# Masked copy of the transposed score maxima: one VectorE product of 512 columns, or four ScalarE copies of 128

**Profile.** One profiled execution on the slowest core, in us unless ns is written; L12 is line 12 of the kernel. 1 busy time (PEld: TensorE's weight loads), 2 busy tenths in 40 slices (PEclk: granted clock), 3 DMA queues, 4 the chain that ended last, 5 costly groups with the idle time before them and its releaser, 6 DMA issues.

```text
span 452.0 us, 4855 instructions
## 1 busy us (share of the span) xinstructions
PE 338.6 (75%) x1736; PEld 168.9 (37%) x1736; DVE 295.7 (65%) x606; ACT 148.2 (33%) x215; POOL 89.0 (20%) x77
## 2 busy tenths in 40 slices
PE   4678988978678968676437846267668999999992
PEld 2333454555455343322103321015444444434440
DVE  1565688567746563988897499997666455734534
ACT  1342244422334244564411482212405323322221
POOL 5300002205000010026464005595000000000000
PEclk9686899868885999696755955555956999999998
DMA  8910000010201000000000000000000000000001
GB/s 270 433 44 1 2 0 1 13 37 0 25 1 16 7 2 0 0 0 1 0 0 1 1 1 0 0 0 1 1 1 1 0 1 0 0 1 0 1 0 46
DMA packets 12583, 10.32 MB, mean 23 GB/s; under 512 B 8848, under 2 KB 11024, under 8 KB 12432
## 3 DMA queue, kind: packets, MB, share of 16 engines
q1 hardware_dynamic: 12560, 10.01, 6.9%
HBM read 9.49 MB, written 0.52 MB: 22 GB/s over the span
## 4 chain that ended last, share of the span: by engine, by line
PE 50%; DVE 30%; issue 12%; ACT 5%; POOL 1%; DMA 1%; POOLq 0%; DVEq 0%; SPq 0%; ACTq 0%
DVE k_heads L1004 7%; PE psum L450 7%; DVE neg_max L799 6%; PE psum L588 5%; PE psum L634 5%; PE psum L626 5%; PE psum L602 4%; PE psum L651 4%; DVE k_heads L999 3%; PE psum L401 3%; PE psum L476 3%; PE psum L408 3%; PE psum L499 3%; DVE x_tok L846 2%; DVE stats L834 1%
## 5 line engine op out<-in xcount | busy, mean ns | idle before, releaser
L1221 POOL TENSOR_TENSOR rstd<-var_eps,half 128x4 f32<-128x4 f32 x14 | 14.2, 1012 | 269.7 <-DVE var_eps L839 269.7
L799 DVE TENSOR_REDUCE neg_max<-psum 128x8 f32<-128x1024 f32 x32 | 39.1, 1223 | 28.3 <-PE psum L450 28.3
L672 PE MATMUL psum<-bc_parts,sel_b 96*128 96x512 bf16 x64 | 28.3, 546 | 38.6 <-DVE q_heads L1012 24.7
L1132 ACT ACTIVATE silu<-psum 128x512 f32<-128x512 f32 x42 | 25.1, 598 | 87.4 <-PE psum L634 62.6
L965 DVE TENSOR_TENSOR hidden<-silu,psum 128x512 f32<-128x512 f32 x32 | 22.0, 687 | 36.9 <-ACT silu L1132 36.9
L588 PE MATMUL psum<-hidden,pack_moe 128*128 128x512 f32 x84 | 44.0, 605 | 2.6 <-DVE hidden L945 1.4
L1004 DVE TENSOR_TENSOR_SCAN k_heads<-decay,k_heads 128x1024 f32<-128x1024 f32 x16 | 37.3, 2330 | 0.7 <-ACT decay L1174 0.2
L626 PE MATMUL psum<-x_t,pack_moe 128*128 128x512 f32 x64 | 33.0, 597 | 0.8 <-ACT probs L1113 0.8
L1174 ACT ACTIVATE decay<-att_t,neg_a 128x508 f32<-128x508 f32 x32 | 21.0, 711 | 32.7 <-DVE k_heads L1004 32.4
L1232 POOL TENSOR_TENSOR x_res<-x_res,h_tok 128x512 f32<-128x512 f32 x14 | 30.8, 2200 | 1.1
L672 PEld LDWEIGHTS psum<-bc_parts,sel_b 96*128 96x128 bf16 x64 | 4.7, 108 | 60.7 <-DVE q_heads L1012 34.3
(11 more groups left out here) (188 smaller groups left out, 623.7 us busy)
## 6 DMA issues: line engine op xcount, KB each, us to landing
pack_moe<-in_pack_moe SPq DMA_DIRECT2D x1, 3076.0 KB, 17.5
ctx_sb<-in_ctx_t SPq DMA_DIRECT2D x2, 512.0 KB, 9.3
pack_moe<-in_pack_moe SPq DMA_DIRECT2D x1, 968.0 KB, 10.2
rows_sb<-in_rows SPq DMA_DIRECT2D x1, 896.0 KB, 7.3
x_tok<-in_x SPq DMA_DIRECT2D x2, 256.0 KB, 3.4
decay<-in_ik_row SPq DMA_DIRECT2D x1, 512.0 KB, 8.3
v_space<-in_taps_row SPq DMA_DIRECT2D x1, 512.0 KB, 3.6
v_heads_x<-in_v_ctx SPq DMA_DIRECT2D x8, 64.0 KB, 3.0
```

Of the source, the lines that this page charges most:

```text
L672: last = mm(dst[:, i, :], sel32_b[0:96, kind * NSTATE + c * NS + i, :], bc_parts[g][:, :], start=True, stop=True)
L799: v.tensor_reduce(by_quad[:, 2 * half:2 * half + 2, 0:4], psum[:, 0:2, :].rearrange("p s (j k) -> p s j k", j=4), AX, ALU.max, negate=True ...
L1132: sc.activation(silu[n % 2][:, :], slot[4 + k % 2][:, 0, :], ACT.Silu).then_inc(silu_ready, 1)
```

**Timings so far.**

| | before |
|---|---|
| median of 3 runs (lowest to highest) | 454.19 us (454.17 to 455.37) |
| the profiled execution's own time | 453.79 us |
| its span in the trace | 452.0 us |
| mean granted TensorE clock | 0.815 |
| busy PE / DVE / ACT / POOL | 338.6 (75%) / 295.7 (65%) / 148.2 (33%) / 89.0 us (20%) |
| chain that ended last | PE 50%, DVE 30%, issue 12%, ACT 5% |

**Computes.**

```python
scores = jnp.einsum('bhqd,bhkd->bhqk', q, k) / math.sqrt(Hd)      # first attention, 16 heads
attn = jax.nn.softmax(scores, axis=-1)
out = jnp.einsum('bhqk,bhkd->bhqd', attn, v)
...
scores = jnp.where(src_mask[:, None, None, :] == 0, -jnp.inf, scores)   # second, 8 heads
...
logits = logits + -1e+30 * (1.0 - mask)                           # third, 8 heads
weights = jax.nn.softmax(logits, axis=-1)
```

**Modification.** The function `maxima_to_rows` moves from VectorE's program to ScalarE's, with the same waits and the same semaphore. The one product of 128x512 becomes four activations of 128x128, each with a column of `max_row` as scale. In ScalarE's order they stand at the place of `maxima_t` in PLAN.

```diff
-            def maxima_to_rows(layer, g, b):
-
-                dve.wait_ge(full[2], nth["max_t", layer, g, b])
-                if b >= 2:
-                    u = 2 * (b - 1) - 1
-                    dve.wait_ge(full[4 + u % 2], nth["scores_t", layer, g, u])
-                v.tensor_tensor(max_t[g][:, b % 2, :, :], slot[2][:, 0:S].unsqueeze(1).broadcast_to([128, 4, S]),
-                                W["max_row"].unsqueeze(2).broadcast_to([128, 4, S]), ALU.mult
-                                ).then_inc(max_t_ready, 1)
...
-                elif step == "maxima_t":
-                    maxima_to_rows(layer, g, n)
...
+            def maxima_to_rows(layer, g, b):
+
+                act.wait_ge(full[2], nth["max_t", layer, g, b])
+                if b >= 2:
+                    u = 2 * (b - 1) - 1
+                    act.wait_ge(full[4 + u % 2], nth["scores_t", layer, g, u])
+                for j in range(4):
+                    last = sc.activation(max_t[g][:, b % 2, j, :], slot[2][:, 0:S], ACT.Copy,
+                                         scale=W["max_row"][:, j:j + 1])
+                last.then_inc(max_t_ready, 1)
...
+                elif step == "maxima_t":
+                    maxima_to_rows(layer, g, n)
```

**After the run.** Change in run time: +0.72%.

| | before | after |
|---|---|---|
| median of 4 runs each (lowest to highest) | 454.18 us (453.87 to 455.37) | 457.86 us (456.90 to 458.15) |
| ratio, 95% interval | | 1.0072, 1.0049 to 1.0096 |
| profiled execution, its span | 453.79, 452.0 us | 457.79, 456.0 us |
| mean granted TensorE clock | 0.815 | 0.813 |
| DVE busy / ACT busy | 295.7 / 148.2 us | 285.7 / 165.2 us |

The account below looks back on a forecast made before the run. The prediction took the attention layers to be bound by PE and DVE handing work to each other, neither alone; 0.65 + 0.25 + 0.3 + 0.3 - 0.68 = +0.8 us gave 455.0 us, range 453.2 to 457.0.

Parts of the forecast that it names:

- What bounds the kernel: Three attention layers: PE and DVE alternate; only two of sixteen maxima copies are on the chain, removing the rest frees nothing.
- The cost of four activations: ScalarE's maxima copy: four overlapping activations of 128 columns take an estimated 1.1 us, 0.4 us more than now.
- The three queues: ScalarE at 92.34, 121.72 and 132.74 us: chain work queues behind other ScalarE work, +0.65, +0.25 and +0.3 us.
- Two other close calls: Two closer calls in other places, which may give +0.3 us together.
- The gain at 309 us: At 308.93 us the DVE copy leaves a stretch that DVE bounds, -0.68 us.
- The sum: Whole kernel: waits of 0.65, 0.25, 0.3 and 0.3 less 0.68 give +0.8 us, 455.0 us.

**Why the prediction was wrong.**

**The main cause.** The kernel went from 454.18 to 457.86 us. The part of it that is shown to be the change's lies in one stretch of the second attention, from the transposed maxima at 92 us to the first mixture, which took 52.2 us in both profiled executions before and 54.86 to 54.93 us in all four of kernels that make three of its copies on ScalarE as the change does: +2.7 us. 1.2 us of it are waits. ScalarE works through its program in order, and at two places the copy of att_t (the transposed output of an attention), on the chain, starts behind four activations of 1.14 us; at a third the maxima start behind the copy of the weighed values. The other 1.5 us, net, are TensorE's clock: in the kernel after a half-clock stretch lies at 111.7 to 115.1 us, under a projection whose two matmuls took 2.08 us in place of 1.12. That these three copies reach the end is shown: with only them on ScalarE the kernel took 458.46 us (1.0059 times the kernel before beside it, 1.0017 to 1.0101), with the same +2.7 us in that stretch. With all sixteen there and twelve more activations at the three places it took 459.86 us, and with the same twelve at places where ScalarE idles 457.00 us. That the waits themselves put half clock under that projection is not shown: with the other thirteen copies on ScalarE and none of the three waits its matmuls took 2.07 us as well, though the whole stretch took only 52.97 us.

**What bounds the kernel.** The prediction said that most of the sixteen copies lie in time in which VectorE waits, so that taking 10.9 us from it frees nothing. That held: in the first attention, with half of the copies, the matmuls from 32.6 to 92.3 us before took 59.65 us and 59.57 us after. The Trainium skill, Perfetto Trace Analysis, section Optimizing Scalar/DVE Operations, says that moving work from VectorE to ScalarE may make sense when VectorE is saturated. In the trace before VectorE was idle for 35% of the span, so that condition was not met, and no gain was measured.

**The cost of four activations.** Forecast as 1.1 us, from a row of 512 and one of 64 columns. Measured 374 ns for one and 1.14 us for four, a start every 0.26 us. Right. The Trainium skill, VectorE: DVE Perf Modes, in its section on the TRN2 errata, gives 172 cycles plus one for each column for ScalarE from PSUM, at 1.2 GHz; for 128 columns that is an estimate of 0.25 us. The spacing measured here, 0.26 us, agrees; the 374 ns from start to end of one is longer.

**The three queues.** Work of ScalarE that the chain waits for was forecast to queue behind the copies at two places and ahead of one at a third, for +0.65, +0.25 and +0.3 us, 1.2 together. By the starts of the same matmuls the waits grew by 0.55, 0.43 and 0.24 us, 1.2 together. Right in place and in sum, each within 0.2 us. At the second place the wait hardly shows: the transposition ahead of it ran at full clock after and at half clock before, which gave back 0.40 us. Two other close calls, forecast as +0.3 us, cost nothing: near 55 us the stretch around kept its length, and in the third attention the transposition of the gates started 2.05 us behind the weighing of the values in both traces.

**The gain at 309 us.** In the third attention the copy was to leave a stretch that VectorE bounds, forecast as -0.68 us. The copy did leave VectorE's chain, and the next matmuls came 0.68 us earlier, but only 0.36 us were left when q_t started and 0.1 us behind the projection. Two things took it back. A small subtraction of 16 columns took 1.12 us there, beside a GpSimd addition of 1.28 us that started 0.2 us ahead of it; at most places it took 0.17 us. And the projection behind it took 4.43 us in place of 4.18, with 0.4 us of it at full clock in place of 0.7. In the kernel before a different small instruction took 1.01 us in the same way, so the stall itself was not new. This term of the sum was mis-sized: about -0.1 us in place of -0.68.

**The step that failed.** The sum took TensorE's times from the rows of before as fixed, and added waits to them. They were not: matmuls on the chain ran at the other clock. The same eight matmuls behind att_t took 2.09 us in place of 1.71, the two of the query projection 2.08 in place of 1.12. In the stretch with the three places the clock added 1.5 us to the 1.2 us of waits, a term that the sum had at nothing. The time at half clock did not even grow (26.4 us before, 25.9 after): it fell on work that the chain waits for. The Trainium skill, TensorE: Matmul & The Clock Gate, section on the HAM clock gate, says that a hardware monitor sets the rate of the PE clock by how busy PE has been. The traces fit that only in part: four executions with the three waits have 25.9 us at half clock in this stretch and both of the kernel before 26.4 and 26.5, but the reordered kernel, one program, had 35.9 and 17.1 us. What moves a half-clock stretch here stays open.

**The rest.** Of the 4.0 us between the two profiled spans 2.7 lie in that stretch, 0.4 behind it, and about 1 us arose before the first maxima copy. A second execution of the kernel before moved that early part by 1.6 us on its own, and with only the three copies of the second attention moved, about 0.9 us appeared at 26 us, where nothing had changed engine. So it is not the work of the copies; whether another change of the program brings it stays open, as both executions of the kernel before took 6.65 us there and all eight of changed kernels 7.19 to 7.65 us. The prediction's range, 453.2 to 457.0 us, allowed neither for this nor for the clock.

**What stays open.** The size of the loss differs from chip to chip: 0.72% (0.49 to 0.96) in the first comparison, 0.32% (-0.10 to 0.74) on another chip, where the kernel before itself was spread over 452.80 to 459.03 us. A straight line through the spans of 136 runs on the chips of this study, span against mean granted clock with one constant for each kernel, puts the kernel after 2.6 us (+-0.6, twice the standard error) over the kernel before at equal clock, the three places alone 2.7 (+-0.7), twelve more activations at the three places 4.5 (+-0.7), the same twelve elsewhere 2.0 (+-0.7), the other thirteen copies 0.9 (+-0.7), and the reordered kernel 0.4 (+-0.6). That is in line with the main cause, but the clock's mean is itself a result of the run, so it is a description and no proof, and it does not say that the other thirteen copies cost nothing: alone on ScalarE they gave 457.16 us, a ratio of 1.0041 (0.9991 to 1.0091), which covers no loss and the whole loss. In the reordered kernel ScalarE copies att_t ahead of the maxima at the first two places, and the maxima ahead of the weighed values at the third. There the wait at the first place fell from 1.25 to 0.67 us, and yet the stretch took 54.79 us in one execution and 50.55 us in another, with 35.9 and 17.1 us at half clock. An estimate by the straight line between these two gives 52.6 us at the 26 us of half clock that the others had, near the 52.2 before and not the 54.9 after, but it rests on two points. On one chip this kernel was 2.5 us faster in the median than the one with the three copies alone on ScalarE, and on another 0.25 us faster than the kernel after, far less than the runs are spread. Which order of ScalarE would give the best time is therefore not settled.

**To carry to other kernels.**

Before work moves to an engine with idle time, look up in the timeline what this engine does next at each of the places, and whether that next thing is on the chain: three of sixteen places alone lost as much as all sixteen here, and a third of ScalarE's time being busy said nothing about them. Where PE changes between both clocks many times in a run, as here, 1.2 us of waits came with another 1.5 us because half clock fell on other work, so such a sum needs a range of some 1 to 2 us (an estimate from this one case) beyond what the waits come to. A gain on VectorE's chain is to be followed through the next three or four instructions before it is counted.

**What was not expected of the hardware.**

- The kernel before, unchanged, gave spans 1.7 us apart in two profiled executions, with 1.6 us of the difference before 33 us and nearly the same lengths of every later stretch: 59.65 and 59.59, 53.23 and 53.24, 114.00 and 114.03, 87.15 and 87.13, 97.84 and 97.83 us.
- The reordered kernel gave 35.9 and 17.1 us at half clock in one stretch in two executions, and a stretch length of 54.79 and 50.55 us, while the kernel after repeated its own to 0.05 us.
- In two of the three executions with thirteen or more copies on ScalarE and the first wait gone, a half-clock stretch of 3.4 us lay at 165 to 170 us, some 30 us behind the last copy of the second attention. From the first matmul of the first mixture to the last matmul both took 302.6 us, against 300.7 in the kernel after.
